# Cross-attention with 51 key blocks: seven blocks of each unit turned on TensorE instead of three, copied in one piece

## The edit

Seven blocks of a unit (44 to 50) are turned on TensorE instead of three. The third DMA transpose now takes 12 blocks instead of 16. The last block is turned whole, its 4 keys with the zeros behind them, and ScalarE copies all seven blocks with one instruction of 448 32-bit integers on 128 partitions, in place of one of 128 and one of 64 integers (the latter on 4 partitions). The turned blocks lie at the end of the same bank. The order of the work is the same.

```diff
-REST0 = PIECES[-1][1] * PER_T
+REST0 = CH - 7
@@
-        rest_ps = o_ps[:, 256:256 + (CH - REST0) * P // 2].bitcast(BF16).rearrange("p (c q) -> p c q", q=P)
+        rest_ps = o_ps[:, 512 - (CH - REST0) * P // 2:].bitcast(BF16).rearrange("p (c q) -> p c q", q=P)
@@ def piece_chunks(p):
             first, end = PIECES[p]
-            return first * PER_T, end * PER_T
+            return first * PER_T, min(end * PER_T, REST0)
@@ def turn_rest(j, i):
                 for c in range(REST0, CH):
-                    keys = min(P, KEYS - c * P)
-                    last = nc.tensor.transpose(rest_ps[0:keys, c - REST0, :],
-                                               prob[parity(i)][:, c * P:c * P + keys].bitcast(BF16), identb[:])
+                    last = nc.tensor.transpose(rest_ps[:, c - REST0, :],
+                                               prob[parity(i)][:, c * P:(c + 1) * P].bitcast(BF16), identb[:])
                 last.then_inc(rest_full, 1)
@@ def keep_rest(j, i):
                 act.wait_ge(rest_full, at(j, 1, i, 1))
                 reach(act, pv_done, at(j, len(PIECES), i - 1, 0))
-                whole, keys = KEYS // P - REST0, KEYS % P
-                nc.scalar.copy(pT[parity(i)][:, REST0:REST0 + whole, :].bitcast(I32), rest_ps[:, 0:whole, :].bitcast(I32))
-                nc.scalar.copy(pT[parity(i)][0:keys, CH - 1, :].bitcast(I32),
-                               rest_ps[0:keys, whole, :].bitcast(I32)).then_inc(rest_read, 1)
+                nc.scalar.copy(pT[parity(i)][:, REST0:CH, :].bitcast(I32), rest_ps.bitcast(I32)).then_inc(rest_read, 1)
```

## The computation

```python
q = _fq_sym(q, axis=-1); k = _fq_sym(k, axis=-1); v = _fq_sym(v, axis=2)   # 8-bit grids
attn = jnp.einsum('bhqd,bhkd->bhqk', q, k)
attn = jax.nn.softmax(attn.astype(jnp.float32), axis=-1)
attn = _fq_unsigned(attn, axis=-1)       # round(x / s) * s with s = max(x) / 255
out = jnp.einsum('bhqk,bhkd->bhqd', attn, v)
```

## The kernel as it stood

| what | value |
|---|---|
| median of 3 runs | 3017.77 us (3012.08 to 3024.11) |
| the profiled execution, its own time | 3012.02 us |
| its span | 3010.2 us |
| busy share of the span: PE, PEld | 85%, 57% |
| busy share of the span: DVE, ACT | 74%, 63% |
| granted clock of TensorE, mean | 0.95 of full speed |
| DMA transposes `pT<-prob`, issue to landing | 384, median 3.9 us |
| exponentials `prob<-e_ps` (L1946) | 896, mean 1098 ns, 982.3 us busy |
| first and last exponential start | 1738.1 us, 2851.5 us |

### One profiled run, no edit

How to read it: one execution, slowest core, us unless ns; L and a number is a source line. 1 busy time by engine, 2 the same in 40 slices (tenths; PEclk the granted TensorE clock), 3 DMA queues, 4 the chain that set the end, 5 groups by cost and what they waited for, 6 DMA issues and landing times. The chain is left out here.

```text
span 3010.2 us, 64131 instructions
## 1 busy us (share of the span) xinstructions
PE 2552.8 (85%) x21550; PEld 1721.4 (57%) x21550; DVE 2217.8 (74%) x4534; ACT 1904.7 (63%) x4303; POOL 564.1 (19%) x937
## 2 busy tenths in 40 slices
PE   4888999999999998997774399988898989889877
PEld 3677777777777777776342244444444444444444
DVE  4555667665666676664557799999998989899856
ACT  3555555554555555552443289989898989899822
POOL 1434333233434343250222000000000000000000
PEclk9999999999999999999997699999999999999989
DMA  2001010010001010000232189999999999999810
GB/s 47 8 22 22 22 23 22 19 22 7 21 22 23 22 23 22 22 12 19 74 78 59 30 166 199 198 188 205 192 197 186 198 188 198 190 192 199 183 49 13
DMA packets 931973, 269.51 MB, mean 90 GB/s; under 512 B 885300, under 2 KB 924984, under 8 KB 930872
## 3 DMA queue, kind: packets, MB, share of 16 engines
q1 hardware_dynamic: 931640, 265.20, 44.3%
HBM read 43.72 MB, written 15.08 MB: 20 GB/s over the span
## 5 line engine op out<-in xcount | busy, mean ns | idle before, releaser
L1971 DVE TENSOR_REDUCE gmax<-a_ps 128x1 f32<-128x512 f32 (+1 forms) x1664 | 1001.6, 660 | 67.0 <-PE a_ps L1868 63.0
L1946 ACT ACTIVATE prob<-e_ps,bias,a_sq 128x1024 int16<-128x1024 f32 (+1 forms) x896 | 982.3, 1098 | 75.9 <-PE e_ps L1878 75.2
L1868 PE MATMUL a_ps<-K,Q 128*128 128x512 bf16 (+1 forms) x1664 | 570.1, 380 | 14.8 <-DMA a_sq<-sq_all 13.5
L1878 PE MATMUL e_ps<-K,Q 128*128 128x512 bf16 (+1 forms) x1664 | 506.1, 380 | 77.6 <-ACT prob L1946 46.7
L920 DVE SCALAR_TENSOR_TENSOR conv<-raw,cw,conv 128x1024 f32<-128x1024 f32 x192 | 274.8, 1432 | 81.0 <-ACT conv L746 79.0
L1878 PEld LDWEIGHTS e_ps<-K,Q 128*128 128x128 bf16 x1664 | 136.5, 98 | 280.6 <-ACT prob L1946 198.6
L1894 PEld LDWEIGHTS o_ps<-V,pT 128*128 128x128 f16 (+1 forms) x6528 | 226.7, 96 | 122.7 <-issue 29.1
L1894 PE MATMUL o_ps<-V,pT 128*128 128x16 bf16 (+1 forms) x6528 | 232.8, 170 | 35.5 <-DMA pT<-prob 34.6
L441 PE MATMUL pj<-xnT,wk 128*128 128x512 f32 x512 | 240.4, 609 | 21.2 <-DMA wk<-in_L_attn_W_qkvz 11.1
L1868 PEld LDWEIGHTS a_ps<-K,Q 128*128 128x128 bf16 x1664 | 153.4, 98 | 168.0 <-DVE gmax L1971 46.5
L745 ACT COPY raw<-pj 128x512 f32<-128x512 f32 x128 | 74.7, 584 | 259.9 <-PE pj L441 259.9
(11 more groups left out here) (250 smaller groups left out, 4565.2 us busy)
## 6 DMA issues: line engine op xcount, KB each, us to landing
wk<-in_L_attn_W_qkvz SPq DMA_DIRECT2D x16, 768.0 KB, 4.7
K<-k_parts SPq DMA_DIRECT2D x16, 600.4 KB, 6.9
k_parts<-k3T SPq DMA_DIRECT2D x25, 384.0 KB, 4.2
cx<-in_ctx SPq DMA_DIRECT2D x25, 256.0 KB, 3.8
pT<-prob SPq DMA_TRANSPOSE x384, 3.9
wo<-in_L_attn_W_out SPq DMA_DIRECT2D x16, 256.0 KB, 4.9
lane_n_dram<-NT SPq DMA_DIRECT2D x256, 8.0 KB, 1.9
V<-Vq SPq DMA_DIRECT2D x16, 204.0 KB, 7.2
```

The costliest lines, as they stand in the source:

```text
L1868: nc.tensor.matmul(a_ps[(i % UNITS + k) % ARING][:, 0:ga(k).stop - ga(k).start], Q[hp][:, t * P:(t + 1) * P], K[hp][:, ga(k)], start=True, ...
L1878: last = nc.tensor.matmul(e_ps[(i + k) % 2][:, s - lo:e - lo], Q[hp][:, t * P:(t + 1) * P], K[hp][:, s:e], start=True, stop=True)
L1946: nc.scalar.activation(prob[parity(i)][:, ge(k)], e_ps[(i + k) % 2][:, 0:ge(k).stop - ge(k).start], ACT.Exp, bias=bias[parity(i)][:, 0:1], ...
L1971: nc.vector.tensor_reduce(gmax[parity(i)][:, k:k + 1], a_ps[(i % UNITS + k) % ARING][:, 0:ga(k).stop - ga(k).start], AX_X, ALU.max).then_i ...
```

## Forecast, written ahead of the run

The prediction took a chain over TensorE and ScalarE to bind the ordinary attention unit. A cost of 54 us less 28 us of waits given back made +26 us, 3044 us, range 3005 to 3068.

## Timing with the edit

Change in run time: +0.69%.

The changed kernel took 3036.08 us (median of 8 runs, 3025.98 to 3044.36), the kernel before in the same comparison 3015.24 us (8 runs): a ratio of 1.0069, 95% interval 1.0049 to 1.0089. It is 0.7% slower. In a later comparison the changed kernel took 3020.02 us beside 3000.47 us, ratio 1.0068 (1.0050 to 1.0086). The profiled execution has a span of 3038.1 us (3010.2 before).

A forecast was written before the change was run, and what follows sets the result against it.

The forecast's parts named there:

- What binds: In an ordinary attention unit a chain over TensorE and ScalarE binds, although the DMA engines are busy all the time (1.01).
- The cost of the turns: Four added turns between second score and copy, 0.10 us apart: the last ends 0.40 us later, some 0.30 reaching ScalarE.
- The cost of the copy: ScalarE's copy as one piece of 448 takes near 0.46 us to the next exponential instead of 0.25, 0.21 more.
- The sum over the units: Full cost over 128 attention units 65 us; taken as 0.42 us a unit, 54 us, as part hides in disturbed units.
- The relief: Four of 48 blocks leave the DMA queue; most of TensorE's 33.6 us of waits for turned blocks vanish, about 28 us back.
- The rival: Saturated DMA queue sets the pace more widely: 0.2 us a unit paid, 45 us back, 2998 us; chance of faster 0.17.

## Looking back

### Why the prediction was right, and which of its terms were wrong

The main cause of the slowdown: four more turns and a longer copy lie on the chain between TensorE and ScalarE that sets the length of an ordinary unit (the time from its short exponential to that of the next). Inside the loop they made it 8.51 us instead of 8.19 us, and with both of them and no block taken from the DMA queue the kernel took 3028.66 us against 3000.47 us before, ratio 1.0101. Taking the four blocks off the queue gave back only 8.6 us of these 28.2 us, since the queue was not what an ordinary unit waited for. The change as a whole took 3036.08 us against 3015.24 us, ratio 1.0069.

- **The direction and the time.** Forecast was 3044 us, +26 us; measured +20.8 us. The cost was put at 54 us and measured as 28.2 us; the relief of the queue was put at 28 us and measured as 8.6 us. Two terms were too large by some 26 and 19 us with opposite signs: that the sum came out close is luck. The direction rests on what binds.
- **What binds.** The step that the chain over TensorE and ScalarE binds, in spite of a DMA share of 1.01, held. With four blocks less on the queue and nothing in their place the ordinary unit stayed at 8.19 us. With three blocks turned whole and copied in one piece, and all 48 others by DMA, it was 8.15 us; four more turns alone made it 8.29 us, the longer copy alone 8.37 us, both 8.51 us.
- **The cost of the turns, taken too high.** The prediction took turns 0.10 us apart from the 0.42 us of the old three, and so put the last 0.40 us later, of which 0.30 would reach ScalarE. Seven turns take 0.55 us and three whole ones 0.33 us: (0.55 - 0.33) / 4 = 0.055 us apart. The old three were an odd sample, since the last block of 4 keys made them 0.09 us longer. The turns ended only 0.13 us later than before, and all of that reached the copy: 0.13 us a unit and not 0.30. The 0.1 us between the end of the turns and the copy, which the prediction took for slack, was none: it was 0.11 us before and 0.12 us after. Outside the loop the turns cost nothing (8.24 us a unit with three and with seven). The granted clock in this stretch was 0.97, so nearly all of it was at the higher level, 2.4 GHz. The Trainium skill, TensorE: Matmul & The Clock Gate, section "Wait — 56ns, not 53.3ns?", states 55.6 ns from start to start for back-to-back matmuls of 128 columns at the higher clock; the trace agrees with 0.055 us a turn.
- **The cost of the copy, about right.** Forecast was 0.21 us more up to the next exponential; it was 0.18 us (0.43 against 0.25), and 0.21 us against a single copy of three blocks. In an ordinary unit nothing of it hid: with the longer copy alone the unit was 0.22 us longer. The instruction took 0.53 us. The Trainium skill, ScalarE: Activation LUTs, section "What ACT_TABLE_LOAD costs", has 186 ns + 0.833 ns an element for an ACTIVATE with immediate scale and bias. As an estimate from that page 448 elements would take 559 ns. The copies in the traces took 529 ns for 448 elements and 261 ns for 128: the slope agrees, (529 - 261) / 320 = 0.84 ns an element, and the whole is 30 ns below the page's.
- **The sum over the units, too high.** The prediction charged 0.42 us to each of 128 units, 54 us. The ordinary units in the loop grew by 0.32 us, the 32 units outside it by 0.20 (the copy alone), and some units of the kernel before were already 8.25 to 8.51 us long and grew by less. Over the 102 units that were under 8.65 us in both traces it is 0.25 us a unit, 25.7 us. With seven blocks turned and copied and all 48 others still sent by DMA the kernel took 28.2 us more than before (3028.66 against 3000.47 us), and 35.0 us more in another comparison (3036.11 against 3001.11 us).
- **The relief, the step that failed.** The prediction expected most of the 33.6 us of waits for turned blocks to vanish, 28 us back. 27.5 us of 34.6 us stayed (22.5 us in a second trace), and 8.6 us came back (13 us by an earlier pair of ratios). The waits are not the work of the steady blocks as such: with the reloads of K, Q and V left out they fell to 0.4 us with the same 44 blocks, and the time to 3005.6 us, ratio 1.0013. The reload goes into the same queue ahead of the transposes: one issued right behind it landed after 9.2 us, against a median of 3.7 us, and with four blocks less behind it most of the waiting stays.
- **The rival: the full queue sets the pace and the kernel gets faster.** It would have needed a cost of only 0.2 us a unit and 45 us back. Alone, at the old pace, the relief did give 20.9 us (ratio 0.9933), more than the 11.7 us that vanished from the waits for turned blocks, so the queue mattered more there than these waits show. A part of the rest may be TensorE's clock, which fell to 0.50 behind the long waits: it was at the lower level for 41.0 us of the attention before and for 34.8 us with the relief alone. The relief did not shorten the pauses of TensorE at the start of a pass of the loop that no wait explains: they came to 16.4 us before, 16.2 us with the relief alone and 15.9 us after, five each time.

Open is whether and why the relief gives less at the new pace, 8.6 us against 20.9 us. A reason that fits is that longer units leave the queue more time to catch up behind a reload: the waits were already down to 27.8 and 29.8 us in the slower kernel that still sent 48 blocks. That is argued and not isolated. The interval of the 20.9 us is 13 to 27 us (0.9911 to 0.9955), the 8.6 us are uncertain by up to some 7 us, and in the traces of the attention the two are closer, 15.3 and 11.1 us, so the two may also be the same.

### What to carry to other kernels

A queue that is 100% busy need not bind: look whether the ordinary step of the loop waits for it, and whether its waits follow a large transfer in the same queue. Here nearly all of the waits needed that transfer (0.4 us were left without it), so moving steady work onto the two engines that set the pace cost 0.32 us in every ordinary unit of the loop for relief in a few. To price more of a small operation, take the distance between equal ones; a group whose last member has another shape gives a wrong step.

### What the runs showed of the hardware

- A turn of a block of only 4 keys, in place of a whole one, made three turns longer and not shorter: 0.42 us against 0.33 us.
- One copy of 192 integers on 128 partitions (0.31 us, 0.20 us up to the next exponential) was quicker than one of 128 integers and one of 64 on 4 partitions (0.25 us up to the next). Together the two simplifications gave a ratio of 0.9986 (0.9973 to 1.0000), at the edge of the noise.
- A long wait of TensorE costs more than its own length. Behind one of 3.12 us the granted clock was 0.50 and two matmuls of 512 columns took 1.06 us, against 0.59 us at the higher clock.
